# Image keys and values of the second cross attention moved to the end of the first expert stage

## The chip, the cores and the metric

The kernel runs on one core of one Trainium2 chip. The metric is the device time of one execution in microseconds (us). The kernel before takes 2936.36 us in the median of three runs (2933.42 to 2939.56). The one profiled execution took 2934.04 us; the span of its trace is 2932.2 us.

Engines in the rows: PE is TensorE (PEld its weight loads), DVE is VectorE, ACT is ScalarE, POOL is GpSimd, SP is the queue that issues the plain DMAs.

## The reference

Two layers of three parts each run one after the other on 512 tokens of width 512 (four groups of 128 rows). The change lies at the border between the mixture of experts of layer 0 and the cross attention of layer 1:

```python
# end of layer 0: eight experts, two of them for each token
y = y + we[:, None] * ((silu(xf @ w1) * (xf @ w3)) @ w2)
# layer 1, cross attention, on layernorm(x) and a context of 8 sequences
ctx_img = context[:, :257]
q = rms_norm(x @ w_q.T + b_q, g_q)
k_img = rms_norm(ctx_img @ w_k_img.T + b_k_img, g_k_img)
v_img = ctx_img @ w_v_img.T + b_v_img
```

`q` depends on `x`, so on the result of the experts. `k_img` and `v_img` depend on inputs alone. `k_img` is normed over its 512 channels, `v_img` is not.

## The kernel before

The kernel is written engine by engine: one program each for SP, GpSimd, ScalarE, VectorE and TensorE, every one in the order in which it is written, joined by counting semaphores. Nothing reorders an engine's work, so a wait on an engine holds up all that stands behind it.

**The experts (`experts`).** The tokens are sorted into 15 blocks of 128 rows. The hidden width of 1408 is cut in 11 pieces (`f` from 0 to 10), so there are 165 units `(f, q)`. For one unit TensorE does `up` (L1690), a transpose (L1699) and `down` (L1707), ScalarE the silu (L721) and the copy of the transpose (L728), VectorE the product (L1225) and the sum into the block's result (L1217). The weights of a piece lie in one of two halves of the arena: even pieces from column 0, odd ones from column 12288. The finished blocks go to memory (`results`, L407), GpSimd gathers for every token its two rows by indirect DMA (`pick_results`, L556), and VectorE adds them to `X` (L1204) and counts `moe_acc`.

**The norm ("cn").** VectorE takes statistics (L1109, L1110), ScalarE the square root (L698), VectorE scales (L1101), TensorE transposes (L1638), ScalarE copies the transposes out (L705).

**Queries.** TensorE makes them with 16 matmuls in f32 (L1886), ScalarE adds the bias and squares (L873, L874), TensorE sums the squares over the channels (L1890).

**Image keys and values (`IMAGE`).** The 2056 image rows of the 8 sequences are cut in chunks 0 to 4: four of 512 columns and one of 8. A chunk has four key units (K, j from 0 to 3), four value units (V), and one unit R that sums the squares of the keys. The order is K0 V0 K1 R0 V1 K2 R1 V2 K3 R2 V3 K4 R3 V4 R4. A K or V unit is 12 matmuls: each f32 operand is split in a high and a low part (`split` in the rows), and high by high, high by low and low by high are added (`M3`, L1630 to L1632). ScalarE makes the high part (L858 and L860 for the two weights, L866 for a chunk), GpSimd, by `rest` (L133), the low part as source minus high part. K is copied out of the accumulation banks by ScalarE (L886), V by VectorE (L1394). The squares of the keys are made and added by GpSimd (`squares_image`, L590 and L592, seven operations for a chunk); from unit R follow a square root on ScalarE (L893), a reciprocal (L1397) and four scalings (L1399) on VectorE. VectorE's program has for each chunk the four scalings of chunk n ahead of the four copies of V of chunk n + 1.

**Waits around the change.** The units use all eight accumulation banks in turn, and a unit waits until the bank's contents of eight units before are copied out. On GpSimd the low part of the text keys' weight (`WKS4`), whose high part ScalarE makes behind the query copies (L876), stands ahead of the squares of chunk 0. All image work starts behind `moe_acc`.

## Time and profile before

| | |
|---|---|
| median of three runs | 2936.36 us (2933.42 to 2939.56) |
| the profiled execution | 2934.04 us, span 2932.2 us |
| TensorE busy | 2704.5 us, 92% |
| VectorE, ScalarE, GpSimd busy | 1250.9, 1098.3, 814.8 us |
| chain that ended last, by engine | TensorE 62%, "issue" 21%, GpSimd 8%, VectorE 5%, ScalarE 2% |
| TensorE between the last expert matmul and the norm's first transpose | idle 24.91 us |

The page sums the whole program; the change touches only the stretch from about 1180 us to about 1430 us of the span, so the rows are read by time there. A row of the timeline gives the start, the busy time, the engine and line, what is written from what, and in brackets how long the engine was idle before it and what released it. `PEclk` is the granted clock of TensorE as a share of 2.4 GHz: 1.00 is 2.4 GHz, 0.50 is 1.2 GHz.

### The profile page before, as it was taken

Reading aid. Unit: us, or ns where it says so; the run is one execution under the profiler, and the core shown is the slowest. Engines: PE = TensorE matmul, PEld = TensorE weight load, DVE = VectorE, ACT = ScalarE, POOL = GpSimd, SP = SyncE. Lnnn points to the kernel's source line nnn. Section 1 sums busy time; section 2 is a strip of 40 time slices with the busy share of each in tenths; the row PEclk is TensorE's granted clock in tenths of the full one; section 3 lists DMA queues with packets and bytes.
Section 4 is the critical chain, followed back from the end, with each engine's and each line's share of the span. In section 5 each row is a group of like instructions: output and inputs, shape, how many; then the busy total and the mean of one; then the engine's idle time right before and its main releaser. Section 6 shows DMA issues by size and latency. Waiting matters only on the chain.

```text
span 2932.2 us, 38483 instructions
## 1 busy us (share of the span) xinstructions
PE 2704.5 (92%) x13172; PEld 1965.9 (67%) x13172; DVE 1250.9 (43%) x2606; ACT 1098.3 (37%) x2445; POOL 814.8 (28%) x610
## 2 busy tenths in 40 slices
PE   8999999997599999969799999999999999889696
PEld 5888888874377777738577777877776455445375
DVE  4433333336443333333264455446446164365143
ACT  4555555543111111131254554455454155225111
POOL 2444444430100000044514404422440432152101
PEclk9999999998799999979799999999999999999798
DMA  4222222224433344243111011011102220102332
GB/s 187 90 94 87 92 92 87 93 103 149 165 133 142 129 161 173 112 156 101 63 46 38 23 52 38 29 38 45 36 23 101 86 88 1 57 1 87 132 124 97
DMA packets 62720, 260.12 MB, mean 89 GB/s; under 512 B 7168, under 2 KB 15488, under 8 KB 56976
## 3 DMA queue, kind: packets, MB, share of 16 engines
q1 hardware_dynamic: 60048, 250.22, 22.9%
q0 software_dynamic: 2560, 8.39, 0.9%
q8 instruction: 72, 1.18, 0.2%
q14 instruction: 40, 0.33, 0.0%
HBM read 237.08 MB, written 29.38 MB: 91 GB/s over the span
## 4 chain that ended last, share of the span: by engine, by line
PE 62%; issue 21%; POOL 8%; DVE 5%; ACT 2%; DMA 1%; POOLq 0%; SPq 0%; DVEq 0%; ACTq 0%
PE PS L1690 10%; PE PS L1630 9%; PE PS L1631 9%; PE PS L1632 9%; PE PS L1707 5%; PE PS L1646 5%; POOL ARENA L629 2%; PE PS L2063 2%; POOL split L133 2%; PE PS L2163 2%; POOL ARENA L631 2%; PE PS L2101 2%; PE PS L2110 2%; PE PS L1749 1%; PE PS L2091 1%
## 5 line engine op out<-in xcount | busy, mean ns | idle before, releaser
L1630 PE MATMUL PS<-split 128*128 128x512 f32 (+5 forms) x1716 | 676.4, 394 | 26.1 <-POOL split L133 23.5
L1631 PE MATMUL PS<-split 128*128 128x512 f32 (+5 forms) x1716 | 659.8, 384 | 0.0
L1632 PE MATMUL PS<-split 128*128 128x512 f32 (+5 forms) x1716 | 659.3, 384 | 0.0
L133 POOL TENSOR_TENSOR split<-ARENA,split 128x512 fp32r<-128x512 f32 (+3 forms) x242 | 406.2, 1681 | 890.6 <-ACT split L901 481.5
L1690 PEld LDWEIGHTS PS<-ARENA 128*128 128x128 f32 x1680 | 318.1, 191 | 129.0 <-issue 97.8
L1630 PEld LDWEIGHTS PS<-split 128*128 128x128 f32 (+3 forms) x1716 | 320.6, 187 | 118.2 <-issue 36.3
L1690 PE MATMUL PS<-ARENA 128*128 x1680 | 393.5, 377 | 0.0
L1631 PEld LDWEIGHTS PS<-split 128*128 128x128 f32 (+3 forms) x1716 | 320.7, 187 | 69.6 <-issue 6.1
L1632 PEld LDWEIGHTS PS<-split 128*128 128x128 f32 (+3 forms) x1716 | 320.4, 187 | 67.7 <-issue 0.9
L721 ACT ACTIVATE XNT<-PS 128x128 f32<-128x128 f32 (+1 forms) x210 | 57.9, 276 | 519.3 <-PE PS L1690 519.3
L1707 PE MATMUL PS<-ARENA,XNT 128*128 (+1 forms) x420 | 214.9, 594 | 0.0
L1271 DVE SCALAR_TENSOR_TENSOR PS<-PS,ARENA 128x512 f32<-128x512 f32 (+1 forms) x104 | 72.7, 699 | 283.5 <-ACT ARENA L784 283.5
L556 POOL DMA_INDIRECT ARENA<-result_m,SM x16 | 16.4, 1028 | 603.2 <-DMA result_m<-XNT 598.9
L1217 DVE TENSOR_TENSOR ARENA<-PS,ARENA 128x512 f32<-128x512 f32 x108 | 74.7, 692 | 191.8 <-PE PS L1707 191.8
L1469 DVE RECIPROCAL XNT<-XNT 128x512 f32<-128x512 f32 (+1 forms) x24 | 70.8, 2949 | 200.2 <-ACT XNT L963 200.2
L782 ACT ACTIVATE ARENA<-PS 128x512 f32<-128x512 f32 (+1 forms) x104 | 62.1, 597 | 205.3 <-PE PS L1632 205.3
L1646 PE MATMUL PS<-ARENA 128*128 128x512 f32 x288 | 124.3, 593 | 2.5 <-DVE ARENA L1532 1.8
L907 ACT ACTIVATE ARENA<-PS,VEC 128x512 f32<-128x512 f32 (+1 forms) x96 | 60.8, 633 | 171.9 <-PE PS L1632 171.9
L957 ACT ACTIVATE ARENA<-PS 128x512 f32<-128x512 f32 (+1 forms) x88 | 52.4, 595 | 181.0 <-PE PS L1632 181.0
L133 DVE TENSOR_TENSOR split<-PS,split 128x512 fp32r<-128x512 f32 (+1 forms) x104 | 71.9, 691 | 75.8 <-ACT split L794 75.8
L1951 PE MATMUL PS<-ARENA 64*128 64x512 f32 (+2 forms) x512 | 103.4, 522 | 0.8
L1972 PE MATMUL PS<-CONST,ARENA 128*128 128x128 f32 (+1 forms) x832 | 99.1, 275 | 5.0 <-DVE XN L1460 4.9
(300 smaller groups left out, 3896.9 us busy)
## 6 DMA issues: line engine op xcount, KB each, us to landing
ARENA<-in_m0w SPq DMA_DIRECT2D x88, 768.0 KB, 9.6
ARENA<-in_ctx SPq DMA_DIRECT2D x104, 512.0 KB, 3.5
ARENA<-in_m1w SPq DMA_DIRECT2D x24, 768.0 KB, 9.2
ARENA<-in_ctx SPq DMA_DIRECT2D x16, 1024.0 KB, 4.9
sorted_m<-in_zeros SPq DMA_DIRECT2D x2, 3840.0 KB, 24.4
ARENA<-in_ctx SPq DMA_DIRECT2D x8, 640.0 KB, 3.8
ARENA<-sorted_m SPq DMA_DIRECT2D x18, 256.0 KB, 4.4
result_m<-ARENA SPq DMA_DIRECT2D x18, 256.0 KB, 2.0
```

Source lines behind the costliest of these rows:

```text
L133: return eng.tensor_tensor(dst, src, hi.bitcast(F32), ALU.subtract)
L1217: ins = V.tensor_tensor(SUMS[p][q], PS[:, i % 2, :], SUMS[p][q], ALU.add)
L1271: V.scalar_tensor_tensor(ps, ps, 0.0, KM[0:n, s, :], ALU.max, ALU.add).then_inc(S("unit_ready"), 1)
L1469: link(V.reciprocal(RS4[:, lo:lo + w], RS4[:, lo:lo + w]))
L1630: M(out, a[0], b[0], start=start, stop=False)
L1631: M(out, a[0], b[1], start=False, stop=False)
L1632: return M(out, a[1], b[0], start=False, stop=stop)
L1646: ins = M(PS[:, bank + t, :], lhs[:, k, t * P:(t + 1) * P], rhs[:, k, :], start=(k == 0), stop=(k == nk - 1))
L1690: ins = M(PS[:, 4 + i % 2, 0:2 * m], XTQ[p][q][:, k, :], WB[p][f][:, 2 * P * k:][:, bass.ds(at, 2 * m)], start=(k == 0), stop=(k == KC - 1))
L1707: M(PS[:, i % 2, :], HIDT[0:m, i % 2, :], WB[p][f][0:m, 1024:][:, bass.ds(at, C)], start=True, stop=True).then_inc(S("unit_used"), 1)
L1951: ins = M(PS[:, 2 * d + n, 0:w], QB4[r, p, P * d:P * d + P], KT4[r, p, lo:lo + w], start=True, stop=True)
L1972: ins = nc.tensor.transpose(PS[0:w, TBANK[g], n * P:(n + 1) * P], PB4[:, 2 * (p % 2) + f // CT, lo:lo + w], ident)
```

## The change

1. The loads of chunks 0 and 1 are issued by SP once piece 9 of the experts is used, ahead of the stores of the results. They go to columns 12288 and 14336, in the half that held piece 9; the image values, which had these columns, go to 0 and 2048.
2. ScalarE makes the high parts of the two image weights within the last piece, behind the units (10, 2) and (10, 6). GpSimd makes their low parts ahead of the gathers of the results.
3. Once the last unit is used, ScalarE makes the high parts of chunks 0 and 1. VectorE, not GpSimd, makes the low part of chunk 0, ahead of the sums into `X`; GpSimd that of chunk 1, behind the gathers.
4. TensorE does K0 and V0 (8 units) between the last expert unit and the norm's transposes. ScalarE copies K0 out ahead of the norm, VectorE copies V0 out behind it.
5. The units use four banks (4 to 7) instead of eight, since the norm and the queries need banks 0 to 3; a unit waits for the bank of four units before. The sum of the queries' squares goes to bank 0.
6. The gathered rows (`PICK`) go to column 36128.

```diff
-        IBANK = [(5 + u) % 8 for u in range(len(IMAGE))]
+        IBANK = [4 + u % 4 for u in range(len(IMAGE))]
+        EARLY = 2 * KC
...
# SP
+            sp.wait_ge(S("unit_used"), UNIT0["m0"] + NQ * (NF0 - 1))
             image_in(0)
             image_in(1)
+            results("m0")
+            sp.wait_ge(S("moe_acc"), TT)
...
# GpSimd
             sort_tokens("m0", XN)
-            pick_results("m0")
-
-            pool.wait_ge(S("moe_acc"), TT)
             for n, (W, WS) in enumerate(((WKI4, WKIS4), (WVI4, WVIS4))):
                 pool.wait_ge(S("wk_hi"), 2 + n)
                 rest(pool, WS[1], W, WS[0]).then_inc(S("wk_split"), 1)
+            pick_results("m0")
...
-            rest_image(0)
+            pool.wait_ge(S("cols_split"), SPLIT0 + 1)
             rest_image(1)
+            pool.wait_ge(S("moe_acc"), TT)
...
# ScalarE, in experts
+                    if p == "m0" and units[i] in ((NF0 - 1, 2), (NF0 - 1, 6)):
+                        W, WS = ((WKI4, WKIS4), (WVI4, WVIS4))[units[i][1] // 4]
...
+                        A(WS[0], W, ACT.Copy).then_inc(S("wk_hi"), 1)
...
# ScalarE, behind the experts
+            act.wait_ge(S("unit_used"), UNIT0["m0"] + NQ * NF0)
             image_hi(0)
             image_hi(1)
             act.wait_ge(S("ld_vec"), 32)
+            for j in range(KC):
+                image_key(j, 0, j)
+            act.wait_ge(S("moe_acc"), TT)
+            norm("cn")
...
# VectorE
+                if p == "m0":
+                    dve.wait_ge(S("cols_hi"), SPLIT0 + 1)
+                    rest(V, ILO[0], ICR[0], IHI[0]).then_inc(S("cols_split"), 1)
                 for t in range(TT):
                     dve.wait_ge(S(f"m_pick{t}"), 32 * (GATED[p] + 1))
...
# TensorE
-                if u >= 8:
-                    pe.wait_ge(S(IPER[IMAGE[u - 8][0]]), image_order(u - 8) + 1)
+                if u >= 4:
+                    pe.wait_ge(S(IPER[IMAGE[u - 4][0]]), image_order(u - 4) + 1)
...
+            for u in range(EARLY):
+                image(u)
+            norm("cn")
+            pe.wait_ge(S("moe_acc"), TT)
```

TensorE, from the last two expert units to the image units (`split` is an operand of an image unit), before:

```order
L1699 MATMUL PS<-CONST,XNT 128x128
L1707 ISA
L1707 MATMUL PS<-ARENA,XNT 128x512
L1707 ISA
L1707 MATMUL PS<-ARENA,XNT 128x512
L1638 MATMUL PS<-CONST,XN 128x128 x16
L1886 MATMUL PS<-XNT,ARENA 128x512 x16
L1890 MATMUL PS<-ARENA,CONST 128x512 x4
L1630 MATMUL PS<-split 128x512
```

and after (L1647 to L1649 are the former L1630 to L1632):

```order
L1716 MATMUL PS<-CONST,XNT 128x128
L1724 ISA
L1724 MATMUL PS<-ARENA,XNT 128x512
L1724 ISA
L1724 MATMUL PS<-ARENA,XNT 128x512
L1647 MATMUL PS<-split 128x512
L1648 MATMUL PS<-split 128x512
L1649 MATMUL PS<-split 128x512
```

96 such matmuls (K0 and V0) now stand ahead of the 16 transposes; the norm, the queries and their sums follow, then K1.

GpSimd, from the sorting of the tokens to the squares of chunk 0, before (split36, 37 are the two parts of the image key weight, 38, 39 of the value weight, 31, 26 of chunk 0, 32, 27 of chunk 1, 16, 17 of the text key weight):

```order
L549 DMA sorted_m0<-XN,SM 1920x512 x8
L556 DMA ARENA<-result_m0,SM 128x512 x8
L133 TENSOR_TENSOR split37<-ARENA,split36 128x2048
L133 TENSOR_TENSOR split39<-ARENA,split38 128x2048
L133 TENSOR_TENSOR split26<-ARENA,split31 128x2048
L133 TENSOR_TENSOR split27<-ARENA,split32 128x2048
L600 MEMSET ARENA 128x1024
L133 TENSOR_TENSOR split17<-ARENA,split16 128x2048
L590 TENSOR_TENSOR ARENA<-ARENA 128x512 x2
```

and after:

```order
L550 DMA sorted_m0<-XN,SM 1920x512 x8
L133 TENSOR_TENSOR split37<-ARENA,split36 128x2048
L133 TENSOR_TENSOR split39<-ARENA,split38 128x2048
L557 DMA ARENA<-result_m0,SM 128x512 x8
L133 TENSOR_TENSOR split27<-ARENA,split32 128x2048
L600 MEMSET ARENA 128x1024
L133 TENSOR_TENSOR split17<-ARENA,split16 128x2048
L589 TENSOR_TENSOR ARENA<-ARENA 128x512 x2
```

The two weights' low parts have moved ahead of the gathers, and chunk 0's (split26) has gone to VectorE; the text key weight's low part (split17) is still ahead of the squares.

ScalarE, behind the last expert unit, before:

```order
L728 ACTIVATE XNT<-PS 128x128 x2
L858 ACTIVATE split36<-ARENA 128x2048
L698 ACT_TABLE_LOAD
L698 ACTIVATE SM<-SM 128x1 x4
L705 ACTIVATE XNT<-PS 128x4x128 x4
L860 ACTIVATE split38<-ARENA 128x2048
L866 ACTIVATE split31<-ARENA 128x2048
L866 ACTIVATE split32<-ARENA 128x2048
```

and after:

```order
L728 ACTIVATE XNT<-PS 128x128 x2
L866 ACTIVATE split31<-ARENA 128x2048
L866 ACTIVATE split32<-ARENA 128x2048
L872 ACTIVATE ARENA<-PS,VEC 128x512 x4
L698 ACT_TABLE_LOAD
L698 ACTIVATE SM<-SM 128x1 x4
L705 ACTIVATE XNT<-PS 128x4x128 x4
```

The two weight copies have left this place, and the chunks' high parts and the four copies of K0 (L872) stand ahead of the norm's roots.

## Rows read from the trace of the kernel before

**Rows 1.** Waits of PE: waiter, what it waited for, total us, times, longest.

```profile
PE PS L1638 <- DVE XN L1101: 43.0, 9, 24.9
```

**Rows 2.** Timeline of PE from the last expert units to R0.

```profile
1261.13 1.98 PE L1707 MATMUL PS<-ARENA,XNT 128*128 x4
1288.02 1.11 PE L1638 MATMUL PS<-CONST,XN 128*128 128x128 f32 x4 [24.91 <-DVE XN L1101]
...
1290.91 1.97 PE L1638 MATMUL PS<-CONST,XN 128*128 128x128 f32 x8 [0.34 <-DVE XN L1101]
1293.57 15.84 PE L1886 MATMUL PS<-XNT,ARENA 128*128 128x512 f32 x32 [0.69 <-ACT XNT L705]
1309.25 3.60 PE L1890 MATMUL PS<-ARENA,CONST 128*128 128x512 f32 x8
1312.28 0.79 PE L1630 MATMUL PS<-split 128*128 128x512 f32 x1
...
1345.86 1.02 PE L1917 MATMUL PS<-ARENA,CONST 128*128 128x512 f32 x2
```

**Rows 3.** Timeline of ACT: an expert unit, and the weight copies.

```profile
1229.35 0.28 ACT L721 ACTIVATE XNT<-PS 128x128 f32<-128x128 f32 x1 [2.25 <-PE PS L1690]
...
1281.13 1.91 ACT L858 ACTIVATE split<-ARENA 128x2048 fp32r<-128x2048 f32 x1 [19.56 <-DVE X L1204]
```

**Rows 4.** Timeline of DVE: sums into X, the norm, and the rounds of R.

```profile
1279.56 1.54 DVE L1204 SCALAR_TENSOR_TENSOR X<-ARENA,SM,X 128x512 f32<-128x512 f32 x2 [1.30 <-DMA ARENA<-result_m,SM]
...
1284.88 3.08 DVE L1101 TENSOR_SCALAR XN<-X,SM 128x512 f32<-128x512 f32 x1
...
1347.64 3.35 DVE L1397 RECIPROCAL XNT<-XNT 128x512 f32<-128x512 f32 x1 [11.99 <-ACT XNT L893]
1351.03 5.54 DVE L1399 SCALAR_TENSOR_TENSOR ARENA<-ARENA,VEC,XNT 128x512 f32<-128x512 f32 x4
1356.48 2.47 DVE L1394 COPY ARENA<-PS 128x512 f32<-128x512 f32 x4
...
1397.14 6.05 DVE L1399 SCALAR_TENSOR_TENSOR ARENA<-ARENA,VEC,XNT 128x512 f32<-128x512 f32 x4
...
1417.88 2.74 DVE L1399 SCALAR_TENSOR_TENSOR ARENA<-ARENA,VEC,XNT 128x512 f32<-128x512 f32 x4
```

**Rows 5.** Timeline of POOL: gathers, low parts, squares of chunk 0.

```profile
1266.41 0.98 POOL L556 DMA_INDIRECT ARENA<-result_m,SM  x1 [464.65 <-DMA result_m<-XNT]
...
1271.47 1.43 POOL L556 DMA_INDIRECT ARENA<-result_m,SM  x1 [0.30 <-issue]
...
1283.19 4.49 POOL L133 TENSOR_TENSOR split<-ARENA,split 128x2048 fp32r<-128x2048 f32 x1 [6.47 <-ACT split L858]
...
1312.59 4.62 POOL L133 TENSOR_TENSOR split<-ARENA,split 128x2048 fp32r<-128x2048 f32 x1 [2.82 <-ACT split L876]
...
1319.26 1.51 POOL L590 TENSOR_TENSOR ARENA<-ARENA 128x512 f32<-128x512 f32 x1 [0.60 <-ACT ARENA L886]
...
1326.15 1.30 POOL L592 TENSOR_TENSOR ARENA<-ARENA 128x512 f32<-128x512 f32 x1
```

**Rows 6.** PE stretches: bounds, us, busy (count), PEclk, DMA share, GB/s; last, timeline.

```profile
1266.00:1268.00 2.00, 0.00 (x0) 0.65 0.00 0
...
1296.00:1298.00 2.00, 2.00 (x4) 0.67 0.99 417
...
645.00:646.00 1.00, 0.00 (x0) 0.68 0.83 172
...
652.00:653.00 1.00, 1.00 (x10) 0.90 2.40 1036
...
646.52 6.51 PE L1749 MATMUL PS<-ARENA 128*128 128x128 f32 x32 [2.20 <-issue]
```

**Rows 7.** Groups of DVE by form: line, names and shapes, count | busy us, mean ns | idle before.

```profile
L133 DVE TENSOR_TENSOR split<-PS,split 128x512 fp32r<-128x512 f32 x96 | 66.4, 692 | 70.1 <-ACT split L794 70.1
...
L1330 DVE TENSOR_TENSOR ARENA<-ARENA,SM 128x768 f32<-128x768 f32 x4 | 3.8, 958 | 0.1
```

More of the change, by code:

```diff
@@ L423, in _ @@
                 expert_weights("m0", f)
-            results("m0")
-            sp.wait_ge(S("moe_acc"), TT)
             def image_in(n):
@@ L1373, in _, with image_value @@
             norm("cn")
+            def image_value(u, n, j):
+                dve.wait_ge(S("c_v"), image_order(u) + 1)
+                if n in (2, 3, 4):
+                    dve.wait_ge(S("i_vout"), 32 * n)
+                m = P if n < 4 else B
+                V.tensor_copy(IV[n][0:m, j, :], PS[0:m, IBANK[u], :]).then_inc(S("c_vs"), 1)
+            for j in range(4):
+                image_value(KC + j, 0, j)
             dve.wait_ge(S("ld_vec"), 32)
@@ L1388, in _ @@
                 w = IW[n]
-                if kind == "V":
-                    dve.wait_ge(S("c_v"), image_order(u) + 1)
-                    if n in (2, 3, 4):
-                        dve.wait_ge(S("i_vout"), 32 * n)
-                    m = P if n < 4 else B
-                    V.tensor_copy(IV[n][0:m, j, :], PS[0:m, IBANK[u], :]).then_inc(S("c_vs"), 1)
+                if kind == "V" and n:
+                    image_value(u, n, j)
                 if kind == "R":
@@ L1878, in _, with image @@
             experts("m0")
[L1881 to L1893 removed]
+            def image(u):
+                kind, n, j = IMAGE[u]
                 bank, w = IBANK[u], IW[n]
[L1895 to L1898 removed]
+                if u >= 4:
+                    pe.wait_ge(S(IPER[IMAGE[u - 4][0]]), image_order(u - 4) + 1)
                 if kind == "K":
@@ L1917, in _ @@
                     M(PS[:, bank, 0:w], ones, ACCI[:, 0:w], start=True, stop=True).then_inc(S("c_r"), 1)
+            for u in range(EARLY):
+                image(u)
+            norm("cn")
+            pe.wait_ge(S("moe_acc"), TT)
+            pe.wait_ge(S("ld_cross"), 16 * 3)
+            for j in range(KC):
+                for k in range(KC):
+                    ins = M(PS[:, j, :], WQ4[:, k, j * P:(j + 1) * P], XNT[:, k, :], start=(k == 0), stop=(k == KC - 1))
+                ins.then_inc(S("c_q"), 1)
+            for j in range(KC):
+                pe.wait_ge(S("c_qe"), j + 1)
+                ins = M(PS[:, 0, :], ones, SQQ[:, j, :], start=(j == 0), stop=(j == KC - 1))
+            ins.then_inc(S("c_qr"), 1)
+            for u in range(EARLY, len(IMAGE)):
+                image(u)
             def keys4(b, u, first):
```

47 lines of the change are left out of this document (16 added, 31 removed).

## The prediction

> **What bounds the kernel now.** I read the page first: TensorE is busy 92% of the span and leads the chain that ended last, so time is won where TensorE idles. The list of its waits then says where [rows 1]: the largest total is the norms' transposes behind VectorE, 43.0 us, of which a single wait is 24.9. The timeline puts that wait at the border the change works on [rows 2]: the last expert matmul ends at 1263.11 (1261.13 + 1.98), the first transpose starts at 1288.02. Within it lie, one after the other, the stores of the results, eight gathers (the first at 1266.41 [rows 5]), the sums into X (the last pair 1279.56 to 1281.10 [rows 4]), a weight copy on ScalarE (1281.13, 1.91 us [rows 3]) and the first scaling of the norm at 1284.88, which takes 3.08 us [rows 4] because GpSimd makes a low part from 1283.19 to 1287.68 [rows 5]. From 1288.02 on TensorE is nearly without a gap up to unit R0 at 1345.86 [rows 2]. The idle stretch also costs clock: the granted clock fell within 1266 to 1268 and came back within 1296 to 1298 [rows 6].
>
> R0 is my mark. What follows it (V1, K2, R1 and so on) has the same work and the same waits in both kernels, so the time won at R0 is the time won, less what the rounds behind it lose.
>
> **The work moved into the gap.** From 1312.28 (first image matmul) to R0 at 1345.86 there are 12 units, so a unit takes 33.58 / 12 = 2.80 us and the eight of K0 and V0 take 22.4 us [rows 2].
> Their start: ScalarE begins chunk 0's high part when the last unit is used, 1263.15, and takes 1.91 [rows 3], to 1265.1. VectorE then makes the low part of 128x2048, a form the trace lacks. 512 elements take 692 ns, 768 take 958 [rows 7], so 1.04 ns each, and 2048 come to 0.96 + 1.33 = 2.29 us; the bounds are 2.13 (four times 0.533, that slope with nothing fixed) and 2.77 (four times 0.692). I take 2.3 and 1267.45. GpSimd would take 4.49 [rows 5].
> The clock: TensorE has then been idle 4.3 us, and before the clock had fallen by then (0.65 within 1266 to 1268, so at about 1266.6). It came back, from the start of the queries at 1293.57, at about 1297.3 (0.67 in 1296 to 1298: a third of these 2 us at full clock [rows 6]), so 3.75 us of work at half clock cost 1.9. I charge 1.9; the other restart in the rows [rows 6] lasted from 646.52 to about 652.2 and would cost 2.8.
> The eight units end at 1267.45 + 22.4 + 1.9 = 1291.75.
>
> **What hides under it.** The gathers, the sums and the statistics go on beside. VectorE's low part is over before the sums. The last gathers are followed at once by chunk 1's low part on GpSimd, 4.5 us beside the last two pairs of sums. In before the four scalings L1399 took 2.74 alone and 5.54 to 6.05 beside GpSimd's squares [rows 4], so the sums can be held up by up to the whole 4.5, at least by nothing; I take 2.5 and the last sum at 1283.6. The weight copy no longer stands ahead of the roots (1.9 earlier), and no low part meets the first scaling (2.5 earlier). Before, 9.8 us lay between the last sum (1281.10) and the last eight transposes (1290.91 [rows 2]); without these two it is 5.4, so the last data are ready at 1289.0, with the whole 4.5 at 1291.0. TensorE comes at 1291.75. Cover left: 0.8 to 2.7 us.
> In the last expert piece ScalarE gets two copies of 1.91 us; it idles 2.25 in each unit [rows 3], so they fit with 0.3 to spare: between 0 and 0.4 us each, I take 0. GpSimd's two low parts meet only VectorE operations with one operand in the accumulation banks; such an operation (L133) has a mean of 692 ns in a stage where GpSimd makes low parts all the time [rows 7], so 0. SP issues its two loads within the last piece, ahead of the stores' waits: 0. All DMAs stay the same in number.
>
> **From there to R0.** Norm on TensorE, with ScalarE's copies: at most 5.55 (1288.02 to 1293.57, VectorE in the way), at least 2.66 (from the last eight transposes, 1290.91, on) [rows 2]. I take 3.0: queries start at 1294.75. They took 15.68 (1293.57 to 1309.25) with 1.9 lost to the clock, now 13.8: end 1308.55. Their sums of squares take 3.03 (to 1312.28), K1 11.2: TensorE is ready for R0 at 1322.8, which is 23.1 earlier than 1345.86.
> But R0 also needs the squares of chunk 0, and GpSimd has these behind the text key weight's low part, whose high part ScalarE makes only behind the query copies. The queries end at 1309.25 and this low part at 1317.21 (1312.59 + 4.62) [rows 5]: 8.0 us, and not one of them moves. The squares then took until 1327.45, of which 0.60 was a wait for a key that is now long there: 9.6 us. So R0 can start at 1308.55 + 8.0 + 9.6 + 0.2 for the semaphore = 1326.35. Before, the squares were done 18 us ahead of R0; now they are the last to arrive, and TensorE waits 3.5 us. Queued behind the waiting R0 are V1 and all else. The seven squares and sums would take 9.1 at the 1.30 of the last of them and 10.6 at 1.51.
> **Won at R0: 1345.86 - 1326.35 = 19.5.**
> The wait has a price beyond itself. An idle 2.2 us from 644.3 on was followed by a fall of the clock within 645 to 646 (0.68) and half clock to about 652.2 (0.90 in 652 to 653) [rows 6]. I expect a fall after 3.5 us too, and 4.8 us of work at half clock (between the two above, 3.75 and 5.7): 2.4 lost, 0 if the clock holds, 2.8 at most. The Trainium skill says the same in general in "TensorE: Matmul & The Clock Gate", section "What's actually happening": the throttled state is the default and activity releases it. [...]
>
> **Four banks instead of eight.** K of chunk n + 1 now waits for V of chunk n to be copied out by VectorE, and that copy stands behind a reciprocal and four scalings. For round 0: R0 starts at 1345.86, the first copy ends 0.62 (a quarter of 2.47) behind 1356.48, so 11.2 us after R; in the slowest round, with scalings of 6.05, 11.8 [rows 4]. TensorE comes to K after R, whose two passes are busy 1.02 [rows 2], and V's four units, 11.2: after 11.2 to 12.2, I take 11.9. So there is no wait even in the slowest; with the semaphore I charge 0.1 for each of three rounds, 0.3 in all. Bounds 0 and 1.5.
>
> **Sum.** 19.5 - 2.4 - 0.3 = 16.8. The profiled execution took 2934.04, so 2917.2. The median shown is 2.3 above that execution, which would give 2919.6; I say 2918.
>
> **Rivals.**
> A. *The gap fills and nothing waits at R0* (the squares come in time, or the clock holds as well). For it: one of the squares' operations takes 1.30 and another 1.51 [rows 5], so their sum isn't fixed. Against: 3.5 us have to vanish, and seven times 0.21 are 1.5. It wins 20 to 23, so 2911 to 2914.
> B. *More is lost to clock and to the shared VectorE and GpSimd path than I charge*: a further fall in the norm, where TensorE works in short bursts, sums into X held up beyond the cover. Each fall costs 1.9 to 2.8, the hold-up 1 to 3; three of these leave 9 to 11: 2923 to 2927.
> C. *The gap isn't filled*, the change does not do what it says: the units wait in it for some part (chunk 1's low part is not needed by K0 and V0; the weights' low parts are due 25 us earlier). Nothing in the rows holds them beyond 1268. The time would be that of before, 2932 to 2937.
> D. *The four banks turn the rounds over to VectorE.* Place: the first K unit behind V1, V2 and V3. The rows show the chain at 11.2 to 11.8 against 11.9. If the next chunk's low part (4.6 us on GpSimd [rows 5]) falls on the scalings, the chain is 1.78 (R to reciprocal) + 3.39 + 4.6 + 6.05 + 0.62 = 16.4, so 4.5 of wait a round, and with the clock falling each time (2.8) 7.3; three rounds cost 22, more than the 19.5 - 2.4 won: 2939, slower. It decides from 11.9 us on, and turns the sign at 5.7 a round. Against it: in round 0 the low part follows the squares at once, from 1326.15 to 1330.75, and the scalings begin 5.17 behind R0, at 1331.5; in the later rounds both keep their old places. The Trainium skill has a rule for it, in "SBUF — State Buffer", section "Who interferes with whom": a VectorE instruction with two SBUF inputs and a GpSimd instruction that reads SBUF exclude each other, and the first to issue holds on to its end. By it D needs only a shift of 0.8 us in GpSimd's end; the trace agrees in kind, with 5.54 against 2.74 for the same four scalings [rows 4].
> E. *TensorE stays at half clock through all eight early units*: 22.4 more instead of 1.9, 20.5 beyond what is charged, so 3.7 slower than before: 2937.7, no change that can be told. Both restarts in the rows came back within 5.7 us.
>
> **Chances.** My forecast 62%, A 12%, B 14%, C and E 8%, D 4%. The forecast's own range is 2914 to 2922. The range for 8 in 10 takes in A's better end and most of B: 2911 to 2927. About 0.2%, 5.9 us, is what a measurement of this kernel can tell from no change; faster by more are the forecast, A and B and some of C: 0.89. Within it 0.07, slower 0.04.
>
> **What the profile of the changed kernel would show.** Right: image matmuls of TensorE from about 1267.5 to 1292 at half clock first; no idle time over 2 us ahead of the queries; a wait of TensorE's R0 of 3 to 4 us, released by GpSimd's squares, and half clock behind it; the first scaling of the norm 0.55 us long; ScalarE's two weight copies inside the last piece with TensorE's unit time unchanged. Wrong: K0 starting after 1269, K2, K3 or K4 waiting over 1 us for VectorE's copies, or the transposes waiting for VectorE. If R0 follows K1 without a wait I have mis-sized the GpSimd chain.

## The result, and the profile after

The changed kernel takes 2917.18 us in the median of four runs (2914.97 to 2919.19), the kernel before 2935.31 (2933.42 to 2939.56, four runs). The ratio is 0.9936, with an interval of 0.9924 to 0.9947: 18.1 us less. 2918 was forecast.

The profiled execution took 2918.5 us, 15.5 less than that of before. The page shows TensorE with the same work in a shorter span, and GpSimd and VectorE with the same shares of the chain as before within a point:

```profile
PE 2707.1 (93%) x13172; PEld 1967.2 (67%) x13172; DVE 1253.9 (43%) x2607; ACT 1098.3 (38%) x2445; POOL 812.2 (28%) x609
...
PE 61%; issue 22%; POOL 8%; DVE 5%; ACT 2%; DMA 1%; POOLq 0%; SPq 0%; DVEq 0%; ACTq 0%
```

The list of TensorE's waits of after (total us, times, longest) is the next view. The norms' transposes behind VectorE stood first with 43.0 us, nine waits and a longest of 24.9 [rows 1]; the long one is gone with two short ones:

```profile
PE PS L1647 <- POOL split L133: 23.5, 9, 10.8
PE PS L1655 <- DVE XN L1109: 17.3, 6, 9.1
```

The timeline of TensorE after answers [rows 2]: the end of the experts, K0, the norm's transposes, the queries, their sums of squares with K1 behind them, R0, R1, and the first wait that both kernels have alike (in before it is the row of 1450.87 with 10.83):

```profile
1262.77 0.33 PE L1716 MATMUL PS<-CONST,XNT 128*128 128x128 f32 x1 [0.98 <-DVE XNT L1236]
1262.97 1.98 PE L1724 MATMUL PS<-ARENA,XNT 128*128 x4
...
1269.28 0.80 PE L1647 MATMUL PS<-split 128*128 128x512 f32 x1 [4.33 <-DVE split L133]
...
1294.17 1.91 PE L1655 MATMUL PS<-CONST,XN 128*128 128x128 f32 x16
1296.92 3.27 PE L1930 MATMUL PS<-XNT,ARENA 128*128 128x512 f32 x7 [0.84 <-ACT XNT L705]
...
1310.76 3.60 PE L1934 MATMUL PS<-ARENA,CONST 128*128 128x512 f32 x8
...
1328.72 1.10 PE L1921 MATMUL PS<-ARENA,CONST 128*128 128x512 f32 x2 [3.26 <-POOL ARENA L591]
...
1353.52 1.02 PE L1921 MATMUL PS<-ARENA,CONST 128*128 128x512 f32 x2
...
1435.50 0.80 PE L1647 MATMUL PS<-split 128*128 128x512 f32 x1 [10.84 <-POOL split L133]
```

The idle 24.91 us have become 4.33 ahead of K0 and 3.26 ahead of R0. Counted from the last expert matmul's end (1262.97 + 1.98 = 1264.95, in before 1263.11), R0 starts 63.77 us later, where it was 82.75: 19.0 us are won there. That end itself lies 1.84 later than in before's execution. The timelines differ by about as much from the first query matmuls of the program, far ahead of any edit. In before's execution these 32 matmuls began at 14.63 and were busy 14.00 us; after:

```profile
14.56 16.22 PE L1749 MATMUL PS<-XNT,ARENA 128*128 128x512 f32 x32 [0.69 <-ACT XNT L705]
```

Why they differ there isn't shown. The edits change nothing at that place, but the traces divide by kernel: 14.00 in the two of kernels written from before (before and experiment 1), 15.6 to 16.8 in the nine of kernels written from the changed one. The transpose of the last expert unit, where the compared stretch starts, lies at 1259.12 to 1264.11 in these nine and at 1260.93 and 1261.05 in the two, so whole executions of like kernels differ by some microseconds that say nothing on the edits.

So kernels are compared below by a **section time** inside the trace: from the transpose of the last expert unit (the row with a wait of 0.98 above, 1262.77; in before it starts at 1260.93) to that common wait's row. It is 1450.87 - 1260.93 = 189.94 us before and 1435.50 - 1262.77 = 172.73 after: 17.2 won. R2 in between, the third unit of its kind, is the sharper mark. The **time to R2** is 1391.98 - 1260.93 = 131.05 before and 1376.58 - 1262.77 = 113.81 after, again 17.2. What follows R2 is the same work in all kernels, and yet takes 57.3, 58.9 or 60.5 us in the eleven traces, with a different granted clock (rows in experiment 8, table behind experiment 9). So a difference in section time of up to 3.2 us can come from there alone. The rows in before, and R2 in after:

```profile
1391.98 1.02 PE L1917 MATMUL PS<-ARENA,CONST 128*128 128x512 f32 x2
...
1450.87 0.80 PE L1630 MATMUL PS<-split 128*128 128x512 f32 x1 [10.83 <-POOL split L133]
```

```profile
1376.58 1.02 PE L1921 MATMUL PS<-ARENA,CONST 128*128 128x512 f32 x2
```

The granted clock in four stretches of after (bounds, us, TensorE busy, granted clock, DMA share, GB/s) answers [rows 6]:

```profile
1268.00:1269.00 1.00, 0.00 (x0) 0.68 0.00 0
1275.00:1276.00 1.00, 1.00 (x5) 0.91 0.70 209
1329.00:1330.00 1.00, 1.00 (x4) 0.90 0.00 0
1333.00:1334.00 1.00, 1.00 (x6) 0.90 0.00 0
```

A mean of 0.68 is about a third of that us at 2.4 GHz and the rest at 1.2: the clock fell at about 1268.4, in the wait for K0, and came back at about 1275.2. It fell again at about 1329.8, just behind the wait for R0, and was back at about 1333.2.

VectorE's timeline of after: the low part of chunk 0, the last six of the eight sums into X, and the first and last scaling of the norm. It answers [rows 4].

```profile
1266.93 2.29 DVE L133 TENSOR_TENSOR split<-ARENA,split 128x2048 fp32r<-128x2048 f32 x1 [1.25 <-ACT split L866]
1276.68 1.54 DVE L1215 SCALAR_TENSOR_TENSOR X<-ARENA,SM,X 128x512 f32<-128x512 f32 x2 [1.24 <-DMA ARENA<-result_m,SM]
1279.51 7.44 DVE L1215 SCALAR_TENSOR_TENSOR X<-ARENA,SM,X 128x512 f32<-128x512 f32 x4 [1.29 <-DMA ARENA<-result_m,SM]
1289.80 0.55 DVE L1109 TENSOR_SCALAR XN<-X,SM 128x512 f32<-128x512 f32 x1
...
1293.35 0.55 DVE L1109 TENSOR_SCALAR XN<-X,SM 128x512 f32<-128x512 f32 x1
```

And GpSimd's, which answers [rows 5]: the first two gathers, chunk 1's low part, the text key weight's low part, and the squares of chunk 0.

```profile
1267.99 2.09 POOL L557 DMA_INDIRECT ARENA<-result_m,SM  x1 [19.17 <-DMA result_m<-XNT]
1270.38 0.96 POOL L557 DMA_INDIRECT ARENA<-result_m,SM  x1 [0.30 <-issue]
1279.52 4.63 POOL L133 TENSOR_TENSOR split<-ARENA,split 128x2048 fp32r<-128x2048 f32 x1
1314.11 4.61 POOL L133 TENSOR_TENSOR split<-ARENA,split 128x2048 fp32r<-128x2048 f32 x1 [26.14 <-ACT split L887]
...
1327.31 1.26 POOL L591 TENSOR_TENSOR ARENA<-ARENA 128x512 f32<-128x512 f32 x1
```

Set side by side, the two timelines show what bounds the new stretch. GpSimd stands idle for 26.14 us (from the end of the short fill at 1287.01, which itself waits 2.86 for the sums), while the squares of chunk 0, whose keys have long been there, are queued behind a low part that cannot start before the queries end. TensorE waits at R0 for the last of these squares. And the four sums that run beside GpSimd's low part take 7.44 us, where a pair alone takes 1.54.

### The profile page after: what moved, and what is told of

Same layout as the page of the kernel before. It is cut to its first block, busy times and chain, and to the rows that moved or that the text cites. A ratio compares the mean times of both kernels' runs of the same rounds, so it can differ in the third digit from the quotient of the medians.

```text
span 2916.7 us, 38489 instructions
## 1 busy us (share of the span) xinstructions
PE 2707.1 (93%) x13172; PEld 1967.2 (67%) x13172; DVE 1253.9 (43%) x2607; ACT 1098.3 (38%) x2445; POOL 812.2 (28%) x609
## 4 chain that ended last, share of the span: by engine, by line
PE 61%; issue 22%; POOL 8%; DVE 5%; ACT 2%; DMA 1%; POOLq 0%; SPq 0%; DVEq 0%; ACTq 0%
PE PS L1707 10%; PE PS L1647 8%; PE PS L1648 8%; PE PS L1649 8%; PE PS L1724 5%; PE PS L1663 5%; POOL ARENA L629 2%; POOL split L133 2%; PE PS L2084 2%; PE PS L2184 2%; POOL ARENA L631 2%; PE PS L2131 2%; PE PS L2122 2%; PE PS L1766 1%; PE PS L2112 1%
## 5 line engine op out<-in xcount | busy, mean ns | idle before, releaser
L133 POOL TENSOR_TENSOR split<-ARENA,split 128x512 fp32r<-128x512 f32 (+2 forms) x241 | 402.0, 1670 | 1322.4 <-ACT split L909 481.5
L1647 PE MATMUL PS<-split 128*128 128x512 f32 (+5 forms) x1716 | 678.5, 395 | 30.4 <-POOL split L133 23.5
L1649 PE MATMUL PS<-split 128*128 128x512 f32 (+5 forms) x1716 | 660.7, 385 | 0.0
L1707 PEld LDWEIGHTS PS<-ARENA 128*128 128x128 f32 x1680 | 318.2, 191 | 129.1 <-issue 97.6
L1647 PEld LDWEIGHTS PS<-split 128*128 128x128 f32 (+3 forms) x1716 | 321.6, 187 | 123.9 <-issue 35.8
L1649 PEld LDWEIGHTS PS<-split 128*128 128x128 f32 (+3 forms) x1716 | 321.6, 187 | 68.2 <-issue 0.9
L1663 PEld LDWEIGHTS PS<-ARENA 128*128 128x128 f32 x288 | 54.5, 190 | 72.5 <-issue 70.8
```

The costliest lines, as they stand in the source:

```text
L133: return eng.tensor_tensor(dst, src, hi.bitcast(F32), ALU.subtract)
L1647: M(out, a[0], b[0], start=start, stop=False)
L1649: return M(out, a[1], b[0], start=False, stop=stop)
L1663: ins = M(PS[:, bank + t, :], lhs[:, k, t * P:(t + 1) * P], rhs[:, k, :], start=(k == 0), stop=(k == nk - 1))
L1707: ins = M(PS[:, 4 + i % 2, 0:2 * m], XTQ[p][q][:, k, :], WB[p][f][:, 2 * P * k:][:, bass.ds(at, 2 * m)], start=(k == 0), stop=(k == KC - 1))
```

## The experiments

The theory after this trace: what the change wins is the idle stretch, less a new wait at R0 with a fall of the clock (GpSimd's order), less the half clock in K0 (the late start of K0). The rivals were that the four banks cost something, that the edits beside the moved units (loads, splits) bring part of the gain or the loss by themselves, and that TensorE's own order, not GpSimd's, sets the time of R0.

**1. Four banks alone.** The kernel before, with the banks of after and nothing else.

```diff
-        IBANK = [(5 + u) % 8 for u in range(len(IMAGE))]
+        IBANK = [4 + u % 4 for u in range(len(IMAGE))]
...
-                if u >= 8:
-                    pe.wait_ge(S(IPER[IMAGE[u - 8][0]]), image_order(u - 8) + 1)
+                if u >= 4:
+                    pe.wait_ge(S(IPER[IMAGE[u - 4][0]]), image_order(u - 4) + 1)
```

> The kernel before with one part of the change alone: the image units use banks 4 to 7 and wait for the copy out of four units before, and the sum of the queries' squares goes to bank 0. My theory: VectorE's chain from R to the first copy of V takes 11.2 to 11.8 us and TensorE comes after about 11.9, so nothing waits; the periods between R0, R1 and R2 stay 23.06 us and the time is that of before within 1 us: 2935.3. There may be waits in the first round, where ScalarE is held up by the load of chunk 2 in before (its three copies of K1 came as late as 1343.2): V0 and K1 then need banks that K0 and K1 hold, and I expect 2 to 4 us lost at K1 and R0, 2938. Rival: every round loses the 0.5 us or more that the slowest scalings need: 2937 to 2939 with periods of 23.5 or more.

Measured: 2934.82 us, ratio 0.9998 (0.9989 to 1.0008), section time 189.89, time to R2 130.97. TensorE's timeline has R0 and R1 where they were:

```profile
1345.90 1.02 PE L1915 MATMUL PS<-ARENA,CONST 128*128 128x512 f32 x2
...
1368.96 1.02 PE L1915 MATMUL PS<-ARENA,CONST 128*128 128x512 f32 x2
```

A round takes 1368.96 - 1345.90 = 23.06 us, as with eight banks. The banks cost nothing in this kernel, and the loss that I expected in the first round was wrong: the copies were out in time there too.

**2. Everything of the change but the moved units.** Loads, splits, banks and columns as in after, but TensorE does K0 and V0 behind the queries, as before.

```diff
-        EARLY = 2 * KC
+        EARLY = 0
...
# ScalarE
-            for j in range(KC):
-                image_key(j, 0, j)
...
# VectorE
-            for j in range(4):
-                image_value(KC + j, 0, j)
...
```

> The changed kernel with K0 and V0 back behind the queries on TensorE, and their copies out back in the loops of ScalarE and VectorE; all loads and splits stay early, and four banks stay. My theory: the win is the filling of the gap. What is left is the norm's: the weight copy (1.9) is gone from ahead of the roots, the first scaling is 0.55 instead of 3.08 (2.5), but the sums end 4.0 later behind GpSimd's low part. So the transposes start about as in the kernel before (0 to 1 us earlier), and the time is 2935.3 less 0 to 2: 2934.5. GpSimd's squares of chunk 0 are 18 us ahead of R0, so no wait there. Rival: the win came from the splits having moved off the path (they took 4.4 us there) and from the clock; then the time falls to 2925 or below.

Measured: 2937.64 us, ratio 1.0005 (0.9995 to 1.0014), section time 191.63, time to R2 131.12, as in before (131.05). The whole gain comes from the moved units; the other edits together bring nothing. VectorE's timeline and TensorE's wait for the norm, with no unit in the stretch:

```profile
1278.32 7.31 DVE L1213 SCALAR_TENSOR_TENSOR X<-ARENA,SM,X 128x512 f32<-128x512 f32 x4 [1.29 <-DMA ARENA<-result_m,SM]
...
1289.10 1.12 PE L1651 MATMUL PS<-CONST,XN 128*128 128x128 f32 x4 [25.16 <-DVE XN L1107]
```

The sums are held up by GpSimd's low part here too, so TensorE's work is no part of that. What the weight copy and the low part at the first scaling no longer cost is used up by it.

**3. The same, with chunk 1's low part behind the norm.**

```diff
-            rest_image(1)
             pool.wait_ge(S("moe_acc"), TT)
             pool.memset(QB4, 0.0).then_inc(S("cleared"), 1)
+            pool.wait_ge(S("n_xn"), before["cn"] * TT + TT)
+            rest_image(1)
```

> The kernel with K0 and V0 back behind the queries (units_late), and chunk 1's low part behind the norm's last scaling. With the units late the norm is on the path, so what the moved splits do to it must show. My theory: off the norm's path went a weight copy (1.9) and the low part that met the first scaling (2.5), and onto it came chunk 1's low part, which held the sums for 4.3 to 4.6: hence units_late won nothing. Without that the first scaling ends 2.7 us earlier, counted from the last expert unit (24.3 behind it in the kernel with low part 1 late, against 27.0 before), and the time is 2.7 below units_late's ratio: about 2933. Rival: the sums' delay was hidden anyway by ScalarE's or the gathers' part, and the time is that of units_late, 2936 to 2937.

Measured: 2932.24 us, ratio 0.9994 (0.9985 to 1.0003), section time 185.47. TensorE's wait is 2.9 us shorter than in experiment 2, where 2.7 were expected, and a pair of sums takes 1.54 again:

```profile
1280.13 1.54 DVE L1214 SCALAR_TENSOR_TENSOR X<-ARENA,SM,X 128x512 f32<-128x512 f32 x2 [1.39 <-DMA ARENA<-result_m,SM]
...
1287.74 1.12 PE L1652 MATMUL PS<-CONST,XN 128*128 128x128 f32 x4 [22.29 <-DVE XN L1108]
```

That one move in GpSimd's order restores the sums, so its low part was what held them. The section and the time to R2 (126.59) are 4.5 us shorter than before's; the medians can't tell this kernel from before. Of the 4.5, the transposes' earlier start is 2.6. The other 1.9 is clock: it came back at about 1292.6, ahead of the queries, which then took 13.83 us (1293.30 to 1307.13) where before's took 15.68.

**4. The squares of chunk 0 ahead of the text key weight's low part** (from here on the edits are to the changed kernel).

```diff
             pool.memset(QB4, 0.0).then_inc(S("cleared"), 1)
+            pool.wait_ge(S("n_xn"), before["cn"] * TT + TT)
+            squares_image(0)
             pool.wait_ge(S("wk_hi"), 4)
...
-                squares_image(n)
+                if n:
+                    squares_image(n)
```

> The changed kernel with one edit: on GpSimd the squares of chunk 0 stand ahead of the text key weight's low part (and behind the norm's last scaling, so that they do not meet it). My theory: the 3.26 us that TensorE waits at R0, and the half clock behind it (3.3 us at half clock, 1.65 lost), come from GpSimd's chain of weight low part and squares. Then R0 follows K1 without idle time, the clock stays at 1.00 behind it, and R0 lies 3.3 earlier and the end 4.9 earlier than in the changed kernel: 2917.2 - 4.9 = 2912.3. Rival: R0 is as late for another reason (ScalarE's or VectorE's work on the queries), and the wait stays 3 us with another releaser: 2917. Second rival: the order that is won is lost again, since the text weight's low part and chunk 2's low part come later and K2 waits for the latter: K2 is due 12 us after R0 and the two low parts need 9.2 from 1314, so I expect none.

Measured: 2913.51 us, ratio 0.9923 (0.991 to 0.9937), 3.7 us less than after, but the intervals of the two ratios overlap. The trace decides: section time 167.77, 5.0 less, and time to R2 108.91, 4.9 less. GpSimd now makes the squares in its idle stretch, and R0 follows K1 without a wait:

```profile
1294.90 2.16 POOL L589 TENSOR_TENSOR ARENA<-ARENA 128x512 f32<-128x512 f32 x2 [6.01 <-DVE XN L1112]
...
1314.84 9.66 POOL L133 TENSOR_TENSOR split<-ARENA,split 128x2048 fp32r<-128x2048 f32 x2 [11.50 <-ACT split L890]
...
1326.04 1.02 PE L1924 MATMUL PS<-ARENA,CONST 128*128 128x512 f32 x2
```

R0 lies 3.4 us nearer to the end of the experts, and the round from R0 to R1 (1349.10) takes 23.06, where it took 1353.52 - 1328.72 = 24.80 in after. 3.4 + 1.7 = 5.1: the wait and the clock behind it cost what was read from after's trace, and GpSimd's order was their cause.

**5. Chunk 1's low part behind the norm, with the units moved.** The edit of experiment 3, on the changed kernel.

> The changed kernel with one edit: GpSimd makes the low part of chunk 1 behind the norm's last scaling instead of right behind the gathers. My theory: the last two pairs of sums into X took 7.44 us instead of 3.1 because GpSimd's low part held the path that both use, all of its 4.6 us. Without it the four sums take 1.54 a pair with the load between them, the last sum ends near 1282.8 instead of 1286.95, and the norm's data are ready 4 us earlier (1289.8). TensorE comes to the transposes at 1294.2 in both, so the whole time stays within 0.5 us of the changed kernel: 2916.9. Rival: the sums are slow since their gathers land late (the gathers began 1.1 to 1.6 us later); then the last pair still ends after 1286. If the time falls by 2 us or more, the sums were on the path and my account of the cover is wrong.

Measured: 2919.35 us, ratio 0.9943 (0.9929 to 0.9956), no difference from after; section time 172.83, time to R2 113.93 against 113.81. The sums take 1.54 a pair, and the last scaling ends at 1290.72 + 0.55 = 1291.27, long before TensorE is done with V0:

```profile
1282.78 1.54 DVE L1216 SCALAR_TENSOR_TENSOR X<-ARENA,SM,X 128x512 f32<-128x512 f32 x2 [1.21 <-DMA ARENA<-result_m,SM]
1290.72 0.55 DVE L1110 TENSOR_SCALAR XN<-X,SM 128x512 f32<-128x512 f32 x1
...
1294.90 1.91 PE L1656 MATMUL PS<-CONST,XN 128*128 128x128 f32 x16
```

The norm is ready 3.6 us ahead of TensorE. In after it is 0.3 (the last scaling ends at 1293.90, the transposes start at 1294.17), so the hold-up of the sums lies wholly under V0. Curing it alone pays nothing.

**6. Chunk 0's high and low part before the experts end.** The high part goes to columns of its own, so ScalarE can make it behind the last unit's silu, and GpSimd makes the low part ahead of the gathers.

```diff
-        IHI = [leading(at, KC, 512) for at in (4096, 6144, 4096, 6144)] + [leading(4096, KC, B)]
+        IHI = [leading(at, KC, 512) for at in (20480, 6144, 4096, 6144)] + [leading(4096, KC, B)]
...
# GpSimd
+            pool.wait_ge(S("cols_hi"), SPLIT0 + 1)
+            rest(pool, ILO[0], ICR[0], IHI[0]).then_inc(S("cols_split"), 1)
             pick_results("m0")
...
# ScalarE, in experts
+                    if p == "m0" and units[i] == (NF0 - 1, 10):
+                        act.wait_ge(S("ld_image0"), 16)
+                        A(IHI[0], ICR[0], ACT.Copy).then_inc(S("cols_hi"), 1)
...
# ScalarE, behind the experts
-            image_hi(0)
...
# VectorE
-                if p == "m0":
-                    dve.wait_ge(S("cols_hi"), SPLIT0 + 1)
-                    rest(V, ILO[0], ICR[0], IHI[0]).then_inc(S("cols_split"), 1)
```

> The changed kernel, with chunk 0's high part put to column 20480 (free in the last piece) and made by ScalarE behind unit (10, 10), its low part by GpSimd ahead of the gathers; VectorE makes none. So K0 can follow the last expert unit at once. My theory of the first 4.33 us of idle time and 5.9 us at half clock (2.95 lost): both come from the split of chunk 0 waiting for the last unit, so K0 starts at the end of the experts and runs at full clock, and V0 ends 7.3 us earlier (22.4 behind the experts). But then TensorE waits for the norm, whose sums are still held up by GpSimd's low part of chunk 1: the norm's data are ready about 28 us behind the experts (28.9 in the changed kernel, less 1 to 1.5 since VectorE's low part no longer meets the first gather). TensorE idles 4 to 5 us, its clock falls there, and the queries run 2 to 3 us longer: won 1 to 2, lost 2 to 3 of the 3 that K0 no longer loses. So 2915.5, that is 0 to 3 us less than the changed kernel. Rival: the cover of the norm is as wide as I had predicted (0.8 to 2.7 us), then 4 us or more are won.

Measured: 2918.69 us, ratio 0.9939 (0.9926 to 0.9953), no difference from after; section time 174.55, time to R2 114.03. TensorE's timeline shows K0 right behind the last expert matmul, and what took the place of the wait; the second block has two stretches with the granted clock as the column behind the counts:

```profile
1259.32 1.98 PE L1725 MATMUL PS<-ARENA,XNT 128*128 x4
1260.73 0.79 PE L1648 MATMUL PS<-split 128*128 128x512 f32 x1
...
1285.77 0.66 PE L1656 MATMUL PS<-CONST,XN 128*128 128x128 f32 x4 [2.38 <-DVE XN L1113]
...
1291.32 9.01 PE L1931 MATMUL PS<-XNT,ARENA 128*128 128x512 f32 x16 [0.69 <-ACT XNT L707]
```

```profile
1288.00:1290.00 2.00, 1.33 (x6) 0.57 0.96 406
1294.00:1296.00 2.00, 2.00 (x5) 0.72 1.00 407
```

The 4.33 us of idle time and the half clock in K0 are gone. But TensorE now reaches the norm before VectorE has it, waits 2.38 and twice 0.79 us, and works at half clock from about 1288 to 1295. R0 starts 65.9 us behind the last unit's transpose in both kernels: nothing is won. The section is 1.8 us longer, but 1.6 of that lies behind R2.

**7. Chunk 0's low part on GpSimd, ahead of the gathers**, in place of VectorE.

```diff
# GpSimd
+            pool.wait_ge(S("cols_hi"), SPLIT0 + 1)
+            rest(pool, ILO[0], ICR[0], IHI[0]).then_inc(S("cols_split"), 1)
             pick_results("m0")
# VectorE
-                    rest(V, ILO[0], ICR[0], IHI[0]).then_inc(S("cols_split"), 1)
```

> The changed kernel with the low part of chunk 0 on GpSimd ahead of the gathers instead of on VectorE. It takes 4.5 there instead of 2.29, so K0 starts 2.2 later, 6.5 us behind the last expert matmul, and the gathers start 3.4 later but without the 1.1 that the first one was held up: the norm's data come 2.2 later as well. All of R0 and what follows moves by 2.2: 2919.4. Rival: since the clock falls in either case, the half clock ends at the same moment for both and hides half of the delay, 2918.3; or the two waits no longer match and the norm comes last, 2921.

Measured: 2919.79 us, ratio 0.9943 (0.9928 to 0.9958); section time 172.45. In TensorE's timeline the wait for K0 grows by 2.25 us, from 4.33, and the one at R0 stays at 3.25:

```profile
1272.37 0.79 PE L1646 MATMUL PS<-split 128*128 128x512 f32 x1 [6.58 <-POOL split L133]
```

R0 is only 1.2 us later, counted from the last unit's transpose, and the time to R2 is 115.17, 1.4 more than after's; the medians can't tell the two kernels apart. Most of the other microsecond is given back by the clock, as the first rival had it: TensorE starts at 1272.37 and its clock is back at about 1276.0, so 3.6 us of work at half clock where after has 5.9.

**8. Experiments 4 and 5 together.** GpSimd, behind the norm: squares of chunk 0, low part of chunk 1, then the text weight.

> The changed kernel with both GpSimd edits: behind the norm's last scaling first the squares of chunk 0, then chunk 1's low part, then the text key weight's. By my theory the two are independent: chunk 1's low part frees the sums but nothing waits for them (0), and the squares in time save the wait at R0 and the clock behind it (3.7 measured, 4.9 by the trace's stretch). So the time is that of the kernel with the squares first, 2913.5, within 1 us. Chunk 1's low part ends near 1306, ahead of K1 at 1313.8. Rival: with the norm's data 3.6 us ahead of TensorE they are worth something beyond (TensorE's 0.84 us ahead of the queries), 2912.5.

Measured: 2911.43 us, ratio 0.992 (0.9907 to 0.9934), section time 166.29. The section is 1.5 us shorter than with the squares alone, but the edit has no part in that: the time to R2 is 108.99 here and 108.91 there, and the intervals of the two ratios overlap. The 1.5 us lie behind R4, in work that is the same in both. From R4 to the end of the matmuls ahead of the common wait (bounds, us, TensorE busy, granted clock, DMA share, GB/s), in experiment 4 and then here:

```profile
1396.62:1420.46 23.84, 14.17 (x51) 0.71 0.29 103
```

```profile
1394.42:1416.68 22.26, 12.83 (x51) 0.77 0.32 111
```

So experiment 5 on top of experiment 4 wins nothing, as the theory said, and the trace shows no gain by the rival.

**9. Experiments 4, 5 and 6 together.**

> All three edits at once: chunk 0 split within the last piece, squares of chunk 0 and chunk 1's low part behind the norm's last scaling. Here the early K0 should pay: V0 ends 22.4 us behind the experts, the norm's data are ready about 24.5 behind them (28.9, less 3.3 for the sums that no low part holds up, less 1.1 for the first gather), so TensorE waits 1 to 2 us and keeps its clock, and the queries start 26 us behind the experts instead of 32.0: 6 won. With the 4.9 at R0 the sum is 10.9, 2917.2 - 10.9 = 2906.3. Rival: the clock falls in that short wait and 2 to 3 of it are lost: 2909. Second rival: GpSimd becomes the bound (low parts of chunk 1 and the text weight, squares), R0 or K1 wait for it: 2910.

Measured: **2908.45 us** (2907.32 to 2909.43), ratio 0.9905 (0.989 to 0.992). It is 27.5 us faster than before and 8.7 faster than the change as made. The section time is 161.96 and the time to R2 103.04, both 10.8 less than after's. R0 stands 56.63 us behind the last unit's transpose, where experiment 8 has 62.68: 6.05 us nearer, and 6 were expected. TensorE's timeline:

```profile
1290.37 1.31 PE L1659 MATMUL PS<-CONST,XN 128*128 128x128 f32 x8 [0.79 <-DVE XN L1116]
1292.36 7.99 PE L1934 MATMUL PS<-XNT,ARENA 128*128 128x512 f32 x18 [0.69 <-ACT XNT L710]
...
1320.74 1.02 PE L1925 MATMUL PS<-ARENA,CONST 128*128 128x512 f32 x2
```

With the sums free of GpSimd the norm is almost in time, and what remains between K0 and R0 is 0.79 and 0.69 us. The same stretch of time, from the end of the experts on, of after and then of this kernel:

```profile
1264.00:1320.00 56.00, 50.83 (x181) 0.94 0.50 176
```

```profile
1264.00:1320.00 56.00, 54.30 (x202) 1.00 0.51 181
```

The clock did not fall at all in it. Experiment 6 alone was worth nothing, and experiment 5 nothing, alone or on top of experiment 4. Experiment 6 on top of both took 6.0 us off the time to R2. No run has experiments 4 and 6 without 5, so how much of the 6.0 needs the freed sums isn't shown.

All traces by stretch, each one profiled execution, in us. The mark is the transpose of the last expert unit.

| kernel | mark at | mark to R0 | mark to R2 | R2 to common wait | section |
|---|---|---|---|---|---|
| before | 1260.93 | 84.93 | 131.05 | 58.89 | 189.94 |
| after | 1262.77 | 65.95 | 113.81 | 58.92 | 172.73 |
| 1, four banks | 1261.05 | 84.85 | 130.97 | 58.92 | 189.89 |
| 2, units late | 1261.75 | 85.00 | 131.12 | 60.51 | 191.63 |
| 3, the same, low part late | 1263.28 | 80.48 | 126.59 | 58.88 | 185.47 |
| 4, squares first | 1263.52 | 62.52 | 108.91 | 58.86 | 167.77 |
| 5, low part late | 1263.39 | 66.06 | 113.93 | 58.90 | 172.83 |
| 6, chunk 0 early | 1259.12 | 65.88 | 114.03 | 60.52 | 174.55 |
| 7, low part on GpSimd | 1263.61 | 67.15 | 115.17 | 57.28 | 172.45 |
| 8, 4 and 5 | 1261.23 | 62.68 | 108.99 | 57.30 | 166.29 |
| 9, 4, 5 and 6 | 1264.11 | 56.63 | 103.04 | 58.92 | 161.96 |

## Why the prediction was right

The forecast was 2918 and the median 2917.18. Its steps, in its order:

- **The gap takes K0 and V0: right.** K0 started 4.33 us after the last expert matmul; 4.34 was forecast (1267.45 - 1263.11), with the low part at 2.29 us, as worked out from the two smaller forms. Experiment 2 shows that nothing else in the change wins time.
- **Half clock in K0: mis-sized.** TensorE worked at half clock from 1269.28 to about 1275.2, so 5.9 us of work and 2.95 us lost, where the sum charges 1.9. The second restart in [rows 6], charged as a bound at 2.8, was the nearer one. This is the largest miss of the path: V0's end, and with it the transposes, came 29.2 us behind the last expert matmul, not 28.6. The 1.05 more of the clock is partly made good by the units: without the clock's part the eight took 1294.17 - 1269.28 - 2.95 = 21.9 us, not 22.4.
- **The sums under the low part: mis-sized, at no price.** I took 2.5 us of hold-up between bounds of nothing and 4.5. Four sums took 7.44, where two pairs alone take 3.08: 4.4, the upper bound. The low part issued on GpSimd at 1279.52, with the sums at 1279.51, and all the rest of them waited. The last sum ended 22.0 us behind the last expert matmul, not 20.5.
- **The weight copy ahead of the roots: mis-sized, at no price.** I counted all its 1.9 us as won. ScalarE's next work, a table load, starts 1.03 us behind the last sum (1286.95) in after, and 1.96 behind it in before (1283.06, 1281.10), so 0.9 was won; before's copy had partly run beside the statistics:

```profile
1287.98 1.28 ACT L698 ACT_TABLE_LOAD   x1 [3.91 <-DVE SM L1118]
```

- **The cover: held.** My 25.9 us for the norm's data ends with the third of its four scalings. In after that one ends 28.3 us behind the last expert matmul (1292.70 + 0.55), 2.4 late: 1.5 from the sums, 0.9 from the copy. TensorE came at 29.2, so by that count 0.9 us of cover was left, just inside the 0.8 to 2.7. The fourth scaling ended 0.27 ahead of the first transpose. TensorE needs its data only some 1.4 us into the 16 transposes (an estimate: three quarters of their 1.91), so it could have come about 1.7 earlier without waiting. Experiment 5 shows that the hold-up cost nothing.
- **Weight copies and low parts in the last piece, the first scaling at 0.55: right.** The scaling's row above has 0.55 where it had 3.08. ScalarE's copies of 1.91 us at 1231.52 and 1242.31 lie in its idle time, as in this row behind the first of them; TensorE's units there kept their 2.70 us:

```profile
1233.89 0.28 ACT L721 ACTIVATE XNT<-PS 128x128 f32<-128x128 f32 x1 [0.45 <-PE PS L1707]
```

- **Norm and queries: right.** From the transposes to the queries 2.75 us (1294.17 to 1296.92), against 3.0; the queries 13.84 (to 1310.76), against 13.8.
- **The GpSimd chain and the new wait at R0: right, and shown.** From the queries' end to the end of the text weight's low part 7.96 us (8.0), the squares 9.85 from there (9.6), TensorE's wait 3.26 (3.5), the win at R0 19.0 us (19.5). Experiment 4 took the chain away, and the wait went with it.
- **The clock behind R0: right in kind.** It fell, and R0 to R1 took 24.80, not 23.06: 1.7 lost, against 2.4. Half clock lasted 3.4 us of work, less than in either restart of [rows 6].
- **Four banks: 0.3 charged, nothing found**, in experiment 1 and in the round R1 to R2, which took 23.06 in both kernels. In experiments 4 and 6 to 9 that round takes 23.24 to 23.34; in experiment 4 a key unit waits 0.3 us there for VectorE's copy of a value unit, so the margin is as thin as the forecast had it.

The two errors on the clock (1.05 too little in K0, 0.7 too much behind R0) nearly cancel, which is luck. The section time was to fall by 16.8 and fell by 17.2; the profiled executions differ by 15.5, since after's started 1.84 late. The median is 18.1 less than that of before; of after's four runs two lie near 2915 and two near 2919, so that a median within 1 us of the forecast is in part luck, and 2918 was itself a choice between 2917.2 and 2919.6.

**The rivals.** A (nothing waits at R0) did not happen; as experiment 4 it is a kernel of 2913.51, inside the 2911 to 2914 that was given to it. B has its hold-up at the highest size and fails on the cover. C and E are excluded by the timeline. D needed a low part on the scalings of a round. That did not happen in after, where the low part of 1328.53 ends at 1333.08 and the scalings start at 1334.03, and in no experiment was it brought about: in experiment 4 GpSimd's two low parts end at 1324.50, ahead of the scalings at 1331.28, and hold up those of the queries (7.14 us, where after has 5.36). So D did not come, but its price is untested. Its chain also counts a hold-up twice, since the 6.05 of the scalings already lies beside GpSimd's squares.

## What to carry to other kernels

Filling an idle stretch is worth its length less what comes late in its place, and that was found here by following every input of the next meeting point (R0) down the other engines' written order: an engine stood idle for 26 us with due work queued behind a part that could not start. TensorE's waits of 3.3 and 4.3 us cost 1.7 and 3.0 us of half clock on top. A cure for one wait was worth nothing while the next stood close behind it: the early K0 won nothing alone and 6.0 us once the squares and the sums were in time. When a stretch has been filled, count the cover that is left before speeding up what fills it: with about 1.7 us left, a K0 and V0 that end 7 us sooner only turned one wait into another. And compare traces stretch by stretch: work that no edit touches, here that behind R2, differed by up to 3.2 us from trace to trace, and a difference of 1.5 there can look like a gain.

## What the hardware showed beside this

**VectorE with two operands in SBUF against GpSimd.** Four sums on VectorE (two operands in SBUF each) took 7.44 us beside one low part of 4.63 on GpSimd, and the low part took its usual time: GpSimd is not slowed and VectorE stands. Between 1.54 for a pair and 7.44 for four there is room for 4.4 us of standing, nearly the whole of the low part. This is how the Trainium skill puts it in "SBUF — State Buffer", section "Who interferes with whom": an exclusive lock for one whole instruction, not a sharing. The trace agrees. The scalings' 5.54 against 2.74 [rows 4] was a poor measure for it: they lay beside GpSimd's short squares and sums, and these were held up too (1.37 and 1.62 us there, 1.04 and 1.27 in the idle stretch of experiment 4). A single long instruction of GpSimd has to be counted whole.

**A gather beside a VectorE operation with two such operands.** The first gather took 2.09 us, the second 0.96, and before the first took 0.98 [rows 5]. The long one ends at 1270.08 and VectorE's low part lies from 1266.93 to 1269.22. In experiment 6, which takes that low part away, the first gather takes 0.98 again. In all six traces where the low part lies over the gather's start (after, experiments 2, 3, 4, 5 and 8) the gather takes 1.58 to 2.10 and ends 0.85 to 0.86 us behind the end of the low part. So the issue of a gather on GpSimd is held up until such an operation ends. This was no term of the sum; it moved the sums by about a microsecond, under V0.

**The clock.** TensorE's granted clock fell in the idle 4.33 us ahead of K0, about 1.1 us after the idle 3.26 ahead of R0, and after 2.38 followed by 0.79 twice; it stayed at 1.00 in experiment 9 with 0.79 and 0.69. The work done at half clock afterwards was 5.9 us ahead of the norm and 3.4 behind R0, and 3.6 behind the 6.58 us of experiment 7, with the same kind of matmuls: a wait has no fixed price in clock. It also fell without any wait, between R2 and R4, where TensorE counts as busy all the time but does matmuls of 8 columns from 1388.53 on: in after at about 1391.8. The work there is the same in each kernel. In after's 25.82 us the mean granted clock is 0.80, in the 24.20 us of experiment 8 it is 0.86. After:

```profile
1376.58:1402.40 25.82, 25.82 (x113) 0.80 0.22 82
```
